# A two-layer transformer with mixtures of experts: the next batch's norm and the router moved about inside layer 1's attention

## The edit

The next batch's norm before attention is cut into two half batches, at steps 1 and 5 of the batch before, each turned into one shared bank, read by ScalarE, and its rounding remainder taken by GpSimd; the statistics are taken tile by tile in steps of their own. The products of k and v for the next batch lie at other steps. The router's logits and the counts are written to unused columns of the score banks at steps 32 and 40, and not to a shared bank. ScalarE reads the shared banks of the norms and of the front ahead of the other work of its step. The front's VectorE work is cut into smaller pieces over more steps; ranks, the ends of the experts' tiles, the fourfold copies of the rows (ScalarE before) and their last two columns are GpSimd's.

```diff
+    def vector_stat(self, tile, at):
+        k, dve, s = self.k, self.k.dve, self.s_stat
+        if self.s_xn.n:
+            dve.wait_ge(self.s_xn.sem, self.s_xn.n)
+        dve.wait_ge(*k.x_ready[tile])
+        dve.bn_stats(k.stats[:, at, :], k.x[:, tile, :]).then_inc(s.sem, 1)
+        s.up()
+    def vector_mean_var(self, places):
+        k, dve, s = self.k, self.k.dve, self.s_stat
+        dve.wait_ge(s.sem, s.n)
+        for at in places:
+            dve.bn_aggr(k.mv[:, at, :], k.stats[:, at, :]).then_inc(s.sem, 1)
+            s.up()
         self.stats = s.sem, s.n
...
         return a.unsqueeze(1).broadcast_to([P, TT, self.E])
-    def vector_ranks(self, b):
-        dve, then, base, run = self.k.dve, self.then, self.base, self.per[:, 0, :]
+    def ranks(self, v, b):
+        then, base, run = self.then, self.base, self.per[:, 0, :]
         every = self.count[b][1].rearrange("p (t e) -> p t e", e=self.E)
-        dve.wait_ge(*self.count_done[b])
+        self.begin(v)
+        v.wait_ge(*self.count_done[b])
         if b == 0:
-            dve.wait_ge(*self.constants)
-            then(dve.tensor_scalar(self.part_f[:, :], self.part[:, :], float(P), None, ALU.mult))
-            then(dve.memset(base[:, 0, :], 0.0))
+            v.wait_ge(*self.constants)
+            then(v, v.tensor_scalar(self.part_f[:, :], self.part[:, :], float(P), None, ALU.mult))
+            then(v, v.memset(base[:, 0, :], 0.0))
         else:
-            then(dve.tensor_copy(base[:, 0, :], run))
+            then(v, v.tensor_copy(base[:, 0, :], run))
         for t in range(1, TT):
-            then(dve.tensor_tensor(base[:, t, :], base[:, t - 1, :], every[:, t - 1, :], ALU.add))
-        then(dve.tensor_tensor(run, base[:, TT - 1, :], every[:, TT - 1, :], ALU.add))
-        then(dve.tensor_tensor(self.key, self.count[b][0].rearrange("p (t e) -> p t e", e=self.E), base, ALU.add))
+            then(v, v.tensor_tensor(base[:, t, :], base[:, t - 1, :], every[:, t - 1, :], ALU.add))
+        then(v, v.tensor_tensor(run, base[:, TT - 1, :], every[:, TT - 1, :], ALU.add))
+        then(v, v.tensor_tensor(self.key, self.count[b][0].rearrange("p (t e) -> p t e", e=self.E), base, ALU.add))
...
+    def tile_ends(self, v, b):
+        then, E, prefix = self.then, self.E, self.prefix
...
+    def gpsimd_copies(self, b, t, row, ready):
+        pool, r = self.k.pool, (b * TT + t) % len(self.rows)
+        if self.rows_free[r]:
+            pool.wait_ge(*self.rows_free[r])
+        pool.wait_ge(*ready)
+        pool.tensor_copy(self.rows[r][:, :, 0:D], row.unsqueeze(1).broadcast_to([P, self.picked, D])
+                         ).then_inc(self.s_copies.sem, 1)
+        self.copied[b, t] = self.row_ready[b, t] = self.s_copies.up()
+    def gpsimd_place(self, b, t):
+        pool, s, r = self.k.pool, self.s_copies, (b * TT + t) % len(self.rows)
+        pool.wait_ge(*self.weights_done[b])
+        pool.tensor_copy(self.rows[r][:, :, D].bitcast(I32), self.result_of[:, b * TT + t, :]).then_inc(s.sem, 1)
+        s.up()
+        pool.tensor_copy(self.rows[r][:, :, D + 1], self.weight[:, t, :]).then_inc(s.sem, 1)
+        self.end_ready[b, t] = s.up()
...
                 pe.wait_ge(*q_ready[b, h])
             if qt == 0 and h % HPG1 == 0:
                 pe.wait_ge(*k_ready[b, h // HPG1])
+            if b and u % U == ROUTER:
+                front.tensor_router(b - 1, psum[:, n, S - TT * E1:S], h32)
+            if b and u % U == COUNT:
+                front.tensor_count(b - 1, [psum[:, n, S - 2 * TT * E1:S - TT * E1], psum[:, n, S - TT * E1:S]])
             mm = k.mm3(psum[:, n, 0:W], (q[:, i, 0, qt * P:W], q[:, i, 1, qt * P:W]),
                        (kT[:, h // HPG1, 0, 0:W], kT[:, h // HPG1, 1, 0:W]), True, True)
             mm.then_inc(s_s.sem, 1)
             act.activation(e[:, u % NE, 0:W], psum[:, n, 0:W], ACT.Exp, bias=nmax[:, u % NE, :], scale=-1.0,
                            accum_out=rsum[:, u % NE, :]).then_inc(s_e.sem, 1)
             e_done[u] = s_e.up()
+            if b and u % U == ROUTER:
+                e_done[u] = front.scalar_logits(b - 1)
+            if b and u % U == COUNT:
+                e_done[u] = front.scalar_count(b - 1, psum[:, n, S - 2 * TT * E1:S])
         def vector_norm(u):
             m, W = u % NE, (u % TT + 1) * P
...
+            return [psum[:, n, (2 * i + t) * P:(2 * i + t + 1) * P] for i in range(KT)]
...
-        def tensor_front_router(b):
-            front.tensor_router(b, psum[:, take(("router", b)), 0:TT * E1], h)
-        def scalar_front_logits(b):
-            g.free[front_bank["router", b]] = front.scalar_logits(b)
-        def tensor_front_count(b):
-            n = take(("count", b))
-            front.tensor_count(b, [psum[:, n, i * TT * E1:(i + 1) * TT * E1] for i in range(2)])
-        def scalar_front_count(b):
-            n = front_bank["count", b]
-            g.free[n] = front.scalar_count(b, psum[:, n, 0:2 * TT * E1])
         def tensor_front_natural(b, half):
             n = take(("natural", b, half))
             for t in range(2):
-                front.tensor_natural(b, 2 * half + t, [psum[:, n, t * D + i * P:t * D + (i + 1) * P] for i in range(KT)], h)
+                front.tensor_natural(b, 2 * half + t, [psum[:, n, t * D + i * P:t * D + (i + 1) * P] for i in range(KT)], h32)
         def scalar_front_hn(b, half):
             n = front_bank["natural", b, half]
             act.wait_ge(*front.nat_done[b, 2 * half + 1])
-            act.activation(hn.rearrange("p t d -> p (t d)"), psum[:, n, :], ACT.Copy).then_inc(s_hn.sem, 1)
-            g.free[n] = hn_done[b, half] = s_hn.up()
-        def scalar_front_natural(b, t):
-            act.wait_ge(*hn_done[b, t // 2])
-            front.scalar_natural(b, t, [(hn[:, t % 2, :], 0, D)])
+            for t in (2 * half, 2 * half + 1):
+                had = (b, t - 3) if t == 3 else (b - 1, t or 3)
+                if had in front.copied:
+                    act.wait_ge(*front.copied[had])
+                act.activation(hn[t % 3], psum[:, n, t % 2 * D:(t % 2 + 1) * D], ACT.Copy).then_inc(s_hn.sem, 1)
+                g.free[n] = hn_done[b, t] = s_hn.up()
+        def gpsimd_front_copies(b, t):
+            front.gpsimd_copies(b, t, hn[t % 3], hn_done[b, t])
...
+        def tensor_rows(b, half):
+            n = take(("norm", b, half))
+            for t in range(2):
+                at, ready = norm.xn_of[b, 2 * half + t]
+                pe.wait_ge(*ready)
+                for out, i in zip(turned_rows(n, t), range(KT)):
+                    mm = pe.transpose(out, norm.xn[:, at, i * P:(i + 1) * P], k.ident[:, :])
+                mm.then_inc(norm.s_xT.sem, 1)
+                norm.xn_free[at] = h_turned[b, half] = norm.s_xT.up()
+        def scalar_rows(b, half):
+            n, s, cols = front_bank["norm", b, half], k.sem("act_h"), slice(2 * half * P, (2 * half + 2) * P)
+            if half == 0:
+                act.wait_ge(*norm.split_ready[b - 1])
+            if half == 0 and b >= 3:
+                act.wait_ge(*kept[b - 3])
+                act.wait_ge(*front.nat_done[b - 3, TT - 1])
+            act.wait_ge(*h_turned[b, half])
+            for i in range(KT):
+                act.activation(h32[:, i, cols], psum[:, n, 2 * i * P:(2 * i + 2) * P], ACT.Identity,
+                               bias=k.mod[1][:, i, b:b + 1], scale=k.mod[1][:, 2 + i, b:b + 1]).then_inc(s.sem, 1)
+                g.free[n] = h_done[b, half] = s.up()
+        def scalar_rows_hi(b, half):
+            cols = slice(2 * half * P, (2 * half + 2) * P)
+            if half == 0 and norm.split_free[b % 2]:
+                act.wait_ge(*norm.split_free[b % 2])
+            act.wait_ge(*h_done[b, half])
+            act.activation(norm.hh[:, b % 2, :, cols], h32[:, :, cols], ACT.Copy).then_inc(norm.s_hi.sem, 1)
+            hi_done[b, half] = norm.s_hi.up()
+        def gpsimd_rows_lo(b, half):
+            cols = slice(2 * half * P, (2 * half + 2) * P)
+            pool.wait_ge(*hi_done[b, half])
+            pool.tensor_tensor(norm.hl[:, b % 2, :, cols], h32[:, :, cols], norm.hh[:, b % 2, :, cols],
+                               ALU.subtract).then_inc(norm.s_lo.sem, 1)
+            norm.split_ready[b] = norm.s_lo.up()
             h, r = divmod(d + 6, 4)
             return (h, r) if 0 <= h < H1 and r < KT else (None, None)
-        KV_AT = (-31, -19, -7, 9, -15, -11, 1, 5)
+        KV_AT = (-43, -27, -11, 9, -31, -23, -15, -7)
         def kv_at(d):
...
-        ROWS, ROUTER, COUNT, NATURAL, SEND = (21, 25), 29, 37, (41, 61), (45, 50, 62, 66)
-        def fronts(s):
-            for b in range(B - 1):
-                yield b, s - U * (b + 1)
+        NORM_AT, ROWS_AT, NATURAL_AT = (1, 5), (25, 29), (45, 61)
+        COPIES_AT, SEND_AT = (50, 58, 62, 66), (55, 58, 62, 66)
+        def batch_of(s):
+            return divmod(s, U)
...
-            for b, d in fronts(s):
-                if d in ROWS:
```

(194 more changed lines are left out.)

102 lines of the change are left out of this document (62 added, 40 removed).

## The computation

```python
h = _layernorm(x, axis=-1) * (1 + ca) + sa            # norm before the attention
q = (h @ w_q); k, v = split(h @ w_kv)                 # 16 heads of 128, 4 groups of k and v
probs = softmax(where(causal, q @ k.T * SCALE, -inf)) # 512 x 512 for each head
x = x + ga * ((probs @ v) @ w_dense)
h = _layernorm(x, axis=-1) * (1 + cb) + sb            # norm before the experts
scores = softmax(h @ gate_w.T)                        # the router: 32 experts
weights, indices = top_k(scores, 4)
y = sum over experts e of silu(h @ w1[e].T) * (h @ w3[e].T) @ w2[e].T * weight of e
x = x + gb * (y + shared expert of h)
```

## Baseline

| what | value |
|---|---|
| time, median of 3 runs | 1669.6 us (1667.83 to 1672.49) |
| the profiled execution's own time | 1664.17 us, span 1662.8 us |
| TensorE busy with matmuls | 1376.4 us, 83% of the span |
| VectorE busy | 902.6 us, 54% |
| ScalarE busy | 792.7 us, 48% |
| GpSimd busy | 421.5 us, 25% |
| mean granted TensorE clock | 0.905 of full speed |

### One profiled run, no edit

How to read it: one execution, slowest core, us unless ns; L and a number is a source line. 1 busy time by engine, 2 the same in 40 slices (tenths; PEclk the granted TensorE clock), 3 DMA queues, 4 the chain that set the end, 5 groups by cost and what they waited for, 6 DMA issues and landing times.

```text
span 1662.8 us, 23230 instructions
## 1 busy us (share of the span) xinstructions
PE 1376.4 (83%) x6461; PEld 922.6 (55%) x6461; DVE 902.6 (54%) x2694; ACT 792.7 (48%) x1897; POOL 421.5 (25%) x495
## 2 busy tenths in 40 slices
PE   5689998859879956899968897789978878999980
PEld 4334343326546644677756675667766645555550
DVE  4587776424534353665664667475647454333337
ACT  3376665524324413666554565456645532444440
POOL 5254332202446322100000110001000204444443
PEclk9699796768889967999999999999989979999995
DMA  7674380023124331243000000000000184333316
GB/s 213 140 160 100 88 180 3 1 76 137 46 80 155 95 107 45 77 149 94 1 1 14 26 26 1 13 14 26 14 13 14 39 312 146 115 110 112 88 41 253
DMA packets 81258, 138.22 MB, mean 83 GB/s; under 512 B 13788, under 2 KB 52708, under 8 KB 79468
## 3 DMA queue, kind: packets, MB, share of 16 engines
q1 hardware_dynamic: 62960, 95.80, 18.3%
q0 software_dynamic: 15200, 38.25, 8.6%
q10 hardware_dynamic: 2976, 2.69, 0.5%
HBM read 77.20 MB, written 64.20 MB: 85 GB/s over the span
## 4 chain that ended last, share of the span: by engine, by line
PE 63%; DVE 14%; issue 7%; ACT 6%; DMA 6%; POOL 3%; SPq 1%; DVEq 0%; ACTq 0%; POOLq 0%
PE psum L2352 9%; PE psum L122 8%; PE psum L1738 7%; PE psum L124 7%; PE psum L123 7%; PE psum L1709 3%; PE psum L2398 3%; PE psum L802 3%; PE psum L773 3%; PE psum L2231 2%; PE psum L2379 2%; DMA a_stk<-stacks 2%; PE psum L2327 2%; POOL slots L1413 1%; PE psum L697 1%
## 5 line engine op out<-in xcount | busy, mean ns | idle before, releaser
L709 DVE TENSOR_REDUCE a_nmax<-psum 128x2 f32<-128x1024 f32 x128 | 155.1, 1218 | 78.9 <-PE psum L697 78.6
L1679 DVE CUSTOM_DVE_ANT_0 psum<-psum,a_spare 128x128 f32<-128x128 f32 (+3 forms) x256 | 126.8, 495 | 110.8 <-PE psum L124 110.5
L788 ACT ACTIVATE a_et<-psum 128x512 f32<-128x512 f32 x256 | 139.1, 594 | 96.5 <-PE psum L773 94.0
L2418 POOL DMA_INDIRECT results<-r_ys,r_to x134 | 131.6, 982 | 194.4 <-ACT r_ys L2410 183.7
L1690 ACT ACTIVATE a_spare<-psum,a_nmax 128x128 f32<-128x128 f32 (+3 forms) x256 | 134.7, 526 | 95.6 <-DVE a_nmax L1679 94.4
L1738 PE MATMUL psum<-a_et,a_v 128*128 128x512 f32 (+3 forms) x512 | 173.6, 442 | 0.0
L2352 PE MATMUL psum<-m_w,m_xT 128*128 x536 | 164.3, 429 | 3.1 <-ACT m_xT L2335 1.3
L1718 ACT ACTIVATE a_et<-psum 128x128 f32<-128x128 f32 (+3 forms) x256 | 111.6, 436 | 87.3 <-PE psum L1709 82.8
L1413 POOL DMA_INDIRECT slots<-a_rows,f_slot_of x48 | 46.2, 963 | 375.8 <-ACT a_rows L1389 364.9
L2369 DVE TENSOR_TENSOR m_hid<-m_silu,psum 128x128 f32<-128x128 f32 (+1 forms) x134 | 40.5, 302 | 163.7 <-ACT m_silu L2362 160.3
L122 PE MATMUL psum<-a_kT,a_q 128*128 128x128 f32 (+3 forms) x256 | 121.8, 476 | 9.0 <-ACT a_spare L1690 6.5
(11 more groups left out here) (303 smaller groups left out, 3049.9 us busy)
## 6 DMA issues: line engine op xcount, KB each, us to landing
r_xs<-slots SPq DMA_DIRECT2D x134, 129.0 KB, 2.2
slots<-empty SPq DMA_DIRECT2D x12, 1290.0 KB, 6.3
a_stk<-stacks POOLq DMA_DIRECT2D x32, 384.0 KB, 8.5
m_w<-in_experts SPq DMA_DIRECT2D x16, 768.0 KB, 14.3
stacks<-a_qk SPq DMA_DIRECT2D x32, 256.0 KB, 3.4
l_res<-results SPq DMA_DIRECT2D x16, 512.0 KB, 5.4
m_w<-in_experts SPq DMA_DIRECT2D x4, 1216.0 KB, 14.2
stacks<-a_qk SPq DMA_DIRECT2D x32, 128.0 KB, 3.4
```

The costliest lines, as they stand in the source:

```text
L709: dve.tensor_reduce(nmax[:, G % 2, qt, 2 * p:2 * p + 2], psum[:, n:n + 2, :], AX.X, ALU.max, negate=True).then_inc(s_max.sem, 1)
L788: act.activation(et[:, n % NET, 2 * p + hh, :], psum[:, 4 + hh, :], ACT.Exp).then_inc(s_e.sem, 1)
L1679: dve.tensor_tensor_reduce(psum[:, n, 0:W], psum[:, n, 0:W], mask[:, S - W:S], 1.0, BIG, ALU.add, ALU.min, nmax[:, u % NE, :]).then_inc(s_ ...
L2418: pool.indirect_dma_start(results[:, :], bass.IndirectOffsetOnAxis(ap=to[:, i % NI, 0:1].bitcast(U32), axis=0), ys[:, o, :], None, bounds_ ...
```

## A guess before measuring

TensorE was taken to set the pace in layer 1's attention, with at most 53 us of idle time to return. Terms -16 - 8 - 7 + 6 - 6 - 6 = -37 us gave 1633 us, between 1616 and 1653.

## Measured

Faster: a run takes 4.2% less time than it did.

The changed kernel takes 1599.6 us (median of 4 runs, 1585.22 to 1608.46) against 1668.7 us before (4 runs beside it, 1663.62 to 1672.49): ratio 0.9579, 95% interval 0.9503 to 0.9655.

The account below looks back on a forecast made before the run.

Parts of the forecast that it names:

- TensorE sets the pace: Layer 1's attention: TensorE busy 77.14 of 80 us undisturbed; smoothing three 100 us stretches returns at most 53 us, clock apart.
- The wait for the bank that ScalarE empties: TensorE's wait in layer 1's attention, 12.3 us in six: about 7 off, 6 back for six half norms.
- The norm in one piece: Between two steps of layer 1's attention: its transposes' wait, 15.9 us in two records, goes; booked as -16 us.
- Normalised rows ready earlier: Front's transposes wait 10.8 us for normalised rows; made earlier and in smaller lots, 8 us comes off.
- VectorE's congestion at the context's remainder: Wait for the context's remainder, 12.7 us, is largely VectorE's congestion; 6 us comes off.
- The clock: Lost clock shares in the three stretches, 5 + 3 + 5 us, follow idle time; 6 us counted as returning.
- Work moved to GpSimd stays off the chain: GpSimd, busy 2.68 of 100 us in layer 1's attention, should not delay the chain; no us booked.
- The way to a slower kernel: Small VectorE and GpSimd waits delay score steps' maxima and counts: 0.5 us each, +48 - 37, giving 1681 us; slower 0.05.

## Review

### Why the forecast had the direction and half of the size

The main cause of the gain, about half of it, is the order of ScalarE's instructions. The kernel before let ScalarE read the two shared PSUM banks behind the exponentials of each step; the changed one reads them first. That order alone, put into the kernel before, made its attention 32.9 us shorter (657.0 to 624.1 us) and the kernel 34 us faster of the 69; the late order put back into the changed kernel made the stage 28.2 us longer.

The trace of the kernel before shows the mechanism in one place. This is its chain of waits (start, length, what) around a read of turned rows:

```profile
1038.87 0.67 PE psum L1176 x4
...
1041.71 0.23 ACT a_et L1718
...
1042.20 0.56 ACT a_spare L1690 x2
1042.76 0.92 ACT h_a L1185 x2
...
1043.73 0.50 PE psum L122
```

And ScalarE's own instructions there:

```profile
1041.71 0.60 ACT L1718 ACTIVATE a_et<-psum 128x512 f32<-128x512 f32 x1 [3.42 <-PE psum L1709]
1042.20 0.47 ACT L1690 ACTIVATE a_spare<-psum,a_nmax 128x256 f32<-128x256 f32 x1
1042.56 0.20 ACT L1690 ACTIVATION_READ_ACCUMULATOR a_spare<-psum,a_nmax 128x1 f32 x1
1042.65 1.02 ACT L1185 ACTIVATE h_a<-psum,mod 128x256 f32<-128x256 f32 x2
```

TensorE had turned the rows by 1039.54. ScalarE stood idle for 3.42 us up to 1041.71, waiting for the transposes (L1709) that the earlier instruction in its order needs, then did that copy and the exponentials, and read the rows at 1042.65. The product of q (L122) wants the bank that the rows lie in, and starts at 1043.73. The Trainium skill's page "PSUM — Partial Sum Buffer", in "Engine vs sequencer instructions", says that ScalarE's queue is a strict FIFO; the 3.42 us of idleness beside ready work agree.

Point by point, as the forecast put it:

- *TensorE sets the pace, and its idle time in three stretches of 100 us is what can come back, 53 us of it.* Right as a ceiling, but only 31 us of it were booked. Idle time fell by 52.3 us in the last three batches and by 54.8 in the stage, to 4.4% of its length (26.2 of 591.6), close to the undisturbed share of 3.6% (2.86 of 80).
- *The wait for the bank that ScalarE empties: 7 of 12.3 us off, 6 us back for six new half norms.* This is the step that failed. The 12.3 us went whole, and the half norms brought none, because they too are read first; with ScalarE's reads put back behind the exponentials their waits were 5.6 us. Booked -1 us, measured -32.9 us for reading first, which takes in the router's two results and the natural rows (the normed rows turned back for the stores). Their waits (4.2, 3.9 and 6.8 us) stand in the same view, and the sum left them out.
- *The norm in one piece: 16 us.* Its wait is 21.4 us in the stage, in three waits (the forecast's rows began at 830 us, behind the first of them, 5.5 us). It bundles two things: the square root at the head of ScalarE's step (the stage is 11.2 us longer with it put back alone) and the norm itself (9.2 us). With the norm alone put back the wait was 8.9 us; with both, late reads and late rows it was 19.0. Right in size, for 20 us in all. The root's part is a wait in ScalarE's order again: in the kernel before it stood behind statistics that VectorE made at the end of that same step, and the loads of ScalarE's tables for root and exponential, 1.28 us each, fell into the same gap. In the trace before:

```profile
1022.98 1.27 DVE ln_stats L277 x4
...
1024.28 0.39 DVE ln_mean_var L281 x4
...
1024.93 1.11 issue
...
1026.51 1.28 ACT L1690
```

  The 1.11 us of "issue" is the first load, ahead of the root at 1026.03; the 1.28 us behind it is the second. The changed kernel keeps these loads (five ahead of exponentials in either trace) and takes the root at the end of ScalarE's step, where it waits for nothing: at 1006.40 us of the trace after, its load follows the exponentials without a gap. "ScalarE: Activation LUTs" of the Trainium skill, "What ACT_TABLE_LOAD costs", gives about 1283 ns for one, and some 1380 ns of drain besides for each switch; the trace has 1283 ns and no drain, since the exponentials start at 1027.81, 1.30 us after the start of their load.
- *Normalised rows ready earlier: 8 of 10.8 us.* Right as a wait (10.8 to 0 for the front's transposes), and about right as a cost, though it was never undone alone. With these rows late again and the norm, the root and the reads put back too, their wait was 7.7 us, and of the 50.0 us that the stage grew some 7 are left for them (an estimate: 50.0 less 9.2 for the norm, 11.2 for the root and 22.6 for the reads without the half norms').
- *VectorE's congestion at the context's remainder: 6 us.* In the stage this wait (for the rounding remainder of the probabilities' product with v) fell from 7.3 to 4.3 us, half of what was booked; at least 5.4 of the 12.7 us that the forecast read lie outside the stage.
- *The clock: 6 us.* The matmuls shrank by 10.6 us. Before, each of the last three batches held a stretch at the lower of the clock's two levels (1.2 GHz), from 851.0, 1028.5 and 1205.9 us for 6.8 us each, with shorter ones after two of them; after, there is none from 712 us to the stage's end at 1253.
- *Work moved to GpSimd stays off the chain.* Right: GpSimd is busy for 78.7 us of the stage, was 53.2, and no row of VectorE's waits names it.
- *The way to a slower kernel, 0.5 us in each step for the smaller pieces:* not seen. Steps 32 to 47 of the last three batches, where many of these pieces lie, became shorter, by 1.0 to 2.9 us for each eight steps. Steps 48 to 55 of the second and third batch grew by 1.6 and 1.7 us; a product of k stands there now in place of one of v, and the wait for k's remainder grew by 5.8 us in the stage. In the last batch, which has the pieces but no k or v to make, these steps kept their length. The half norms lengthened the first batch's steps 0 to 7 by 3.6 us, which steps 16 to 23 gave back.

The router and counts in unused columns of the score banks are the next part: alone in the kernel before they took 12.9 us from the stage. The parts overlap, since reading first also ends the two waits for router and counts. With the norm in one piece, the old root, late reads and late rows put back, and these columns and the smaller steps left, 15.4 us of the 65.4 remained. How those divide between the columns, the front's rows four steps later, the places of k and v, and the smaller pieces was not tried.

### What to carry to other kernels

When two engines hand a scarce PSUM bank back and forth, look where the read that frees it stands in the reader's order: an engine that is only half busy can still make TensorE wait, and moving the read to the head of the step costs no work. A short instruction whose input comes late (here the square root: some 5 us each time at the head of the step, 0.5 at its end) belongs at the end of the step, or steps later. In a forecast, add up all rows of the wait view that share one cause before any is discounted, and count the clock's return with the idle time.

### What the runs showed of the hardware

The granted clock followed TensorE's long waits. In the kernel before, TensorE stood idle for 7.9 us up to 1031.86 us, waiting for the norm in one piece. At 1028.5, inside this wait, the clock fell to half for 6.8 us, so that the transposes and products behind it ran at half speed (length, then busy times, then granted clock):

```profile
1023.90:1028.50 4.60, 0.03 (x1) 0.00 (x0) 1.30 (x7) 3.72 (x7) 0.00 (x0) 1.00 0.00 0
1028.50:1035.30 6.80, 3.36 (x12) 2.31 (x12) 5.16 (x16) 1.63 (x5) 0.00 (x0) 0.50 0.01 2
1035.30:1042.00 6.70, 4.47 (x25) 3.09 (x24) 4.56 (x11) 2.38 (x6) 2.67 (x2) 1.00 0.00 0
```

The fall at 851.0 lies in the same wait a batch earlier, the one at 1205.9 in a wait of 3.9 us for the front's rows. With these waits gone the falls went away. Many short waits did less: with ScalarE's reads put back behind the exponentials in the changed kernel, TensorE waited for them 15 times, 25.0 us in all and at most 2.1 us each, and the last three batches held one fall of 3.4 us. With ScalarE reading first in the kernel before, the norm's long waits stayed, and so did falls at 851.0 and 1018.3 us, of 10.2 us each. A sixth of the stage's gain, 10.6 of 65.4 us, came as shorter matmuls, from nearly the same number of them (2938 before, 2934 after).
